# Router inputs turned by the DMA queue and split into fp16 halves, with row scales and normalisation on other engines

### What does this kernel compute?

```python
# x (4096, 256); adj (4096, 4096), sparse, non-negative; 8 experts, top 2, DFF 1024
cur  = layernorm(x)
mask = adj > 0
inc  = adj + mask / sqrt(sum(mask, axis=-1))
x1   = x + (inc @ cur) / sum(inc, axis=-1)          # stage 1
xn   = layernorm(x1)                                # normalised rows
p    = softmax(xn @ router_w.T)                     # 8 logits a row
w, idx = top_k(p, 2);  w = w / (sum(w) + 1e-9)
h    = relu(xn @ w1[e].T + b1[e])                   # stage 2, chosen experts only
out  = x1 + sum_k w_k * (h @ w2[e].T + b2[e])
```

### What was edited?

Of the 16 pairs, the first 14 (ROUTED) are turned by two transposing transfers from the fp16 halves that are stored anyway, and multiplied by fp16 halves of the router; VectorE adds the two halves of the product. The last two keep the old way. The routing of a quad shifts one or two tiles later. ScalarE normalises the rows of pairs 0 to 14 and GpSimd makes their scale and shift; GpSimd also runs the head scale's Newton steps for tiles 2 to 30. The eight scatters of a quad are issued in pieces of 3, 3 and 2 (4 and 4 for the last one) between these steps. The exponentials of the split pairs take the scale of the halves back. Two small tiles move onto buffers that exist.

```diff
+ROUTED = NPAIR - 2
...
@@ sync: store_rows
                 sp.wait_ge(rows_low_ready, p + 1)
+                if p < ROUTED:
+                    wait(sp, logits_ready, p)
+                    for half in range(2):
+                        sp.dma_start_transpose(out=xnT_hl[:, half, :, :], in_=xnt_hl[:, half, :]).then_inc(xnT_in, 16)
                 sp.dma_start(xn_rows[rows, :].rearrange("(u p) d -> p u d", u=2),
...
@@ gpsimd
-            def scatter(q):
+            def scatter(q, first=0, end=8):
...
-            pool.wait_ge(wlow_ready, HE * NCH)
-            for e in range(HE):
-                pool.memset(mark[:, e:e + 1], 0.0).then_inc(w_in[e], W_LOADED * (e + 1))
-            for q in range(EQ):
-                scatter(q)
...
+            def newton_step(y, v, a, y0, scale=1.0):
+
+                then(pool.tensor_scalar(a, y0, -0.5 * scale, None, ALU.mult))
+                then(pool.tensor_tensor(a, a, y0, ALU.mult))
+                then(pool.tensor_tensor(a, a, v, ALU.mult))
+                then(pool.tensor_scalar(a, a, 1.5, None, ALU.add))
+                return pool.tensor_tensor(y, a, y0, ALU.mult)
+
+            def head_scale(t):
+
+                b = slice(t % 2, t % 2 + 1)
+                pool.wait_ge(hscale_ready, t)
+                pool.wait_ge(cnt_root_ready, t + 1)
+                pool.wait_ge(mask_sums_ready, t - 1)
+                newton_step(hscale[:, b], cnt[:, b], cnt_newton[:, b], cnt_root[:, b],
+                            1 / (CUR_UP * ADJ_UP ** 2)).then_inc(hscale_ready, 1)
+
+            def norm_scales(p):
+
+                pool.wait_ge(var_root_ready, p + 1)
+                wait(pool, xn_ready, p)
+                then(newton_step(rs2[:, :], var2[:, :], newton2[:, :], root2[:, :]))
+                then(pool.tensor_scalar(shift2[:, :], mv2[:, :, 0], -1.0, None, ALU.mult))
+                pool.tensor_tensor(shift2[:, :], shift2[:, :], rs2[:, :], ALU.mult).then_inc(rs_ready, 1)
+
+            for t in range(2, NT - 1):
+                head_scale(t)
+                q, r = divmod(t - 8, 4)
+                if 0 <= q < EQ - 1 and r < 3:
+                    scatter(q, 3 * r, min(3 * r + 3, 8))
+                if q == EQ - 1 and r < 2:
+                    scatter(q, 4 * r, 4 * r + 4)
+                if t % 2 == 0:
+                    norm_scales((t - 2) // 2)
...
@@ scalar
+            def norm_rows(p):
+
+                act.wait_ge(rs_ready, p + 1)
+                wait(act, rows_low_ready, p)
+                for u in range(2):
+                    ins = act.activation(xnt[:, u, :], x1t[:, 2 * (p % 2) + u, :], ACT.Identity,
+                                         bias=shift2[:, u:u + 1], scale=rs2[:, u:u + 1])
+                ins.then_inc(xn_ready, 1)
...
                 if t % 2 and t >= 3:
+                    norm_rows((t - 3) // 2)
                     rows_high((t - 3) // 2)
-                if t % 4 == 2 and t >= 6:
-                    exps((t - 6) // 4)
+                if t % 4 == 3 and t >= 7:
+                    exps((t - 7) // 4)
...
-                if t % 2 and t >= 3:
-                    copy_turned((t - 3) // 2)
+                if t == NT - 1:
+                    copy_turned(ROUTED)
...
@@ vector
             def less_max(q):
 
                 dve.wait_ge(logits_ready, 2 * q + 2)
-                then(dve.tensor_reduce(mx[:, :], logits, AX, ALU.max))
-                dve.tensor_tensor(z[:, :, :], logits, by_e(mx[:, :]), ALU.subtract).then_inc(z_ready, 1)
+                of = logits
+                if 2 * q < ROUTED:
+                    of = prob2[:, :, :]
+                    then(dve.tensor_copy(of, logits_hl[:, :, 1, :]))
+                    then(dve.tensor_tensor(of, of, logits_hl[:, :, 0, :], ALU.add))
+                then(dve.tensor_reduce(mx[:, :], of, AX, ALU.max))
+                dve.tensor_tensor(z[:, :, :], of, by_e(mx[:, :]), ALU.subtract).then_inc(z_ready, 1)
...
                 if t % 2 and t >= 3:
                     rows_low((t - 3) // 2)
-                if t % 4 == 2 and t >= 6:
-                    first_choice((t - 6) // 4)
                 if t % 4 == 3 and t >= 7:
-                    second_choice((t - 7) // 4)
+                    first_choice((t - 7) // 4)
                 if t % 4 == 0 and t >= 8:
                     list_places((t - 8) // 4)
-                head_scale(t)
                 residual(t - 1)
...
-                if t % 2 == 0 and t >= 2:
-                    norm_rows((t - 2) // 2)
-                if t % 4 == 1 and t >= 5:
-                    less_max((t - 5) // 4)
+                if t % 4 == 2 and t >= 6:
+                    less_max((t - 6) // 4)
+                if t % 4 == 3 and t >= 7:
+                    second_choice((t - 7) // 4)
...
             make_low(NT - 1, 1)
+            first_choice(NQ - 2)
             head_scale(NT - 1)
...
@@ tensor
+            def split_router(pair, at, quad):
+
+                wait(pe, xnT_in, 32 * (pair + 1))
...
+                for u in range(2):
+                    for k in range(2 * DC):
+                        ins = pe.matmul(logits_hl[:, 2 * at + u, :, :], xnT_hl[:, u, k, :], rw_hl[:, k % DC, :, :],
+                                        start=(k == 0), stop=(k == 2 * DC - 1))
+                ins.then_inc(logits_ready, 1)
...
-                if r == 1 and not first:
-                    turn(2 * q - 1)
-                if r == 3:
+                if r == 3 and last:
                     turn(2 * q)
...
-                if r == 1 and not first:
-                    router(2 * q - 1, 1, q - 1)
-                if r == 3:
+                if r == 0:
+                    split_router(2 * q - 2, 0, q - 1)
+                if r == 2 and not first:
+                    split_router(2 * q - 1, 1, q - 1)
+                if r == 3 and last:
                     router(2 * q, 0, q)
```

More of the change, by code:

```diff
@@ L144, in moe_gnn_kernel @@
         xnt_hl = sb("xnt_hl", [P, 2, 2 * D], F16)
-        xnT = sb("xnT", [P, 2 * D])
+        xnT_hl = sb("xnT_hl", [P, 2, 2 * DC, P], F16)
+        xnT = xnT_hl[:, :, :, :].rearrange("p u k r -> p (u k r)").bitcast(F32)
+        rw_hl = sb("rw_hl", [P, DC, 2, E], F16)
         mask_sums = sb("mask_sums", [P, 2, SX])
@@ L172, in moe_gnn_kernel @@
         rs2 = sb("rs2", [P, 2])
+        shift2 = sb("shift2", [P, 2])
         kv = sb("kv", [P, E])
@@ L201, in moe_gnn_kernel @@
         jump = sb("jump", [P, E])
-        early_past = sb("early_past", [1, EARLY, E])
-        early_jump = sb("early_jump", [1, EARLY, E])
+        early_past = place[0:1, :, :, :].rearrange("p c u e -> p (c u) e")[:, 0:EARLY, :]
+        early_jump = oh[0:1, :, :, :].rearrange("p c u e -> p (c u) e")[:, 0:EARLY, :]
         row0 = sb("row0", [1, TILES])
@@ L237, in moe_gnn_kernel @@
         early_xT = PS[:, 7, :].bitcast(F16)
+        logits_hl = PS[:, 4, 0:8 * E].rearrange("p (u h e) -> p u h e", u=4, h=2)
         logits = PS[:, 6, 0:4 * E].rearrange("p (u e) -> p u e", u=4)
@@ L290, in moe_gnn_kernel @@
         xn_ready = sem("xn_ready")
+        rs_ready = sem("rs_ready")
         rows_high_ready = sem("rows_high_ready")
@@ L294, in moe_gnn_kernel @@
         xnT_ready = sem("xnT_ready")
+        xnT_in = sem("xnT_in")
+        rw_high_ready = sem("rw_high_ready")
+        rw_ready = sem("rw_ready")
         logits_ready = sem("logits_ready")
@@ L317, in moe_gnn_kernel @@
         dve_step = sem("dve_step")
+        pool_step = sem("pool_step")
         def wait(eng, s, value):
@@ L584, in _ @@
-            pool.wait_ge(wlow_ready, HE * NCH)
-            for e in range(HE):
-                pool.memset(mark[:, e:e + 1], 0.0).then_inc(w_in[e], W_LOADED * (e + 1))
-            for q in range(EQ):
-                scatter(q)
+                for i in range(first, end):
+                    c, u = divmod(i, 4)
+                    pool.indirect_dma_start(
+                        table, bass.IndirectOffsetOnAxis(slots[:, c, u:u + 1], 0),
+                        entry[:, c, u, :], None).then_inc(table_put, 16)
@@ new lines, in _, with then @@
+            steps = [0]
+            def then(ins):
+                steps[0] += 1
+                ins.then_inc(pool_step, 1)
+                pool.wait_ge(pool_step, steps[0])
+            def newton_step(y, v, a, y0, scale=1.0):
[4 more added lines that the diff above has]
+                return pool.tensor_tensor(y, a, y0, ALU.mult)
@@ new lines, in _ @@
+            for t in range(2, NT - 1):
[7 more added lines that the diff above has]
+                    norm_scales((t - 2) // 2)
+                if t == HE * NCH + 2:
+                    pool.wait_ge(wlow_ready, HE * NCH)
+                    for e in range(HE):
+                        pool.memset(mark[:, e:e + 1], 0.0).then_inc(w_in[e], W_LOADED * (e + 1))
@@ L735, in rows_high, with router_high @@
                 wait(act, rows_out, 32 * p)
+                wait(act, xnT_in, 32 * min(p, ROUTED))
```

(66 more changed lines are left out.)

### Where does the old version spend its time?

How to read it: one execution, slowest core, us unless ns; L and a number is a source line. 1 busy time by engine, 2 the same in 40 slices (tenths; PEclk the granted TensorE clock), 3 DMA queues, 4 the chain that set the end, 5 groups by cost and what they waited for, 6 DMA issues and landing times.

```text
span 906.2 us, 23595 instructions
## 1 busy us (share of the span) xinstructions
PE 864.2 (95%) x7932; PEld 765.8 (85%) x7933; DVE 740.7 (82%) x1609; ACT 586.8 (65%) x807; POOL 296.8 (33%) x225
## 2 busy tenths in 40 slices
PE   0899999999999999999999899999999999999996
PEld 0688888888888888888888789988888888888785
DVE  7999999999999999999999786765565666556785
ACT  3989999989999999999997333432223332223332
POOL 1000000503105014040051565465555555554532
PEclk9999999999999999999999999999999999999999
DMA  9835757586887886868775962354444444443532
GB/s 339 293 120 193 233 186 243 166 299 221 208 319 221 287 294 169 299 193 279 243 214 191 379 153 39 53 84 79 79 70 79 74 74 78 81 74 58 72 59 31
DMA packets 92194, 154.62 MB, mean 171 GB/s; under 512 B 43712, under 2 KB 69696, under 8 KB 82272
## 3 DMA queue, kind: packets, MB, share of 16 engines
q1 hardware_dynamic: 76368, 134.75, 46.7%
q0 software_dynamic: 15760, 19.02, 12.9%
HBM read 115.33 MB, written 31.19 MB: 162 GB/s over the span
## 4 chain that ended last, share of the span: by engine, by line
PE 67%; DVE 17%; DMA 6%; ACT 4%; issue 4%; SPq 1%; POOL 0%; POOLq 0%; ACTq 0%; DVEq 0%
PE PS L1392 7%; PE PS L1603 7%; PE PS L1424 7%; PE PS L1604 6%; PE PS L1605 6%; PE PS L1411 6%; PE PS L1404 6%; PE PS L1564 6%; PE PS L1565 6%; PE PS L1566 6%; DVE W L935 4%; DMA W<-adj_u 2%; DVE W L960 2%; DVE W L966 2%; PE PS L1554 2%
## 5 line engine op out<-in xcount | busy, mean ns | idle before, releaser
L824 ACT ACTIVATE R<-PS,b 128x256 f32<-128x256 f32 x248 | 104.2, 471 | 209.6 <-PE PS L1566 202.1
L617 POOL DMA_INDIRECT out<-stage,dest x71 | 123.4, 1738 | 148.1 <-DVE stage L1252 90.4
L580 POOL DMA_INDIRECT table<-entry,slots x64 | 92.7, 1448 | 239.5 <-DVE slots L1064 221.7
L1603 PE MATMUL PS<-W,R 128*128 x568 | 154.9, 273 | 0.5 <-DVE R L1216 0.5
L1605 PE MATMUL PS<-W,R 128*128 x568 | 154.8, 273 | 0.0
L1604 PE MATMUL PS<-W,R 128*128 x568 | 154.8, 273 | 0.0
L935 DVE SCALAR_TENSOR_TENSOR W<-W 128x2048 f16<-128x2048 f32 x64 | 145.7, 2284 | 2.0 <-ACT W L690 1.8
L1565 PE MATMUL PS<-R,W 128*128 128x256 f16 x464 | 126.5, 273 | 0.0
L1566 PE MATMUL PS<-R,W 128*128 128x256 f16 x464 | 126.5, 273 | 0.0
L1564 PE MATMUL PS<-R,W 128*128 128x256 f16 x464 | 126.5, 273 | 0.0
L1404 PE MATMUL PS<-R,W 128*128 128x257 f16 x1024 | 122.3, 276 | 3.7 <-ACT R L664 3.7
(11 more groups left out here) (215 smaller groups left out, 1292.3 us busy)
## 6 DMA issues: line engine op xcount, KB each, us to landing
W<-adj_u SPq DMA_DIRECT2D x64, 1024.0 KB, 8.1
stage<-w_all SPq DMA_DIRECT2D x32, 512.0 KB, 5.4
W<-w_split SPq DMA_DIRECT2D x12, 1024.0 KB, 8.5
w_split<-stage_h SPq DMA_DIRECT2D x24, 256.0 KB, 3.1
w_split<-stage_l SPq DMA_DIRECT2D x24, 256.0 KB, 3.4
W<-x SPq DMA_DIRECT2D x4, 1024.0 KB, 9.8
x1t<-x SPq DMA_DIRECT2D x16, 256.0 KB, 2.8
xn_rows<-xnt_hl SPq DMA_DIRECT2D x16, 256.0 KB, 7.1
```

Source lines behind the costliest of these rows:

```text
L617: pool.indirect_dma_start(out, bass.IndirectOffsetOnAxis(dest[b][:, s:s + 1], 0), y_out[b][:, s, :], None, compute_op=ALU.add).then_inc(y_ ...
L1603: pe.matmul(o, hh[b][:, fs], w2h, start=(f == 0), stop=False)
```

### How fast was the old version?

| | |
|---|---|
| median of 3 runs | 909.66 us |
| profiled execution | 907.99 us, its span 906.2 us, clock 0.997 |
| PE, DVE, ACT, POOL busy over the span | 864.2, 740.7, 586.8, 296.8 us |
| 100 to 200 us: PE, DVE, ACT, POOL, DMA share | 99.66, 95.78, 93.05, 14.20, 0.63 |
| 200 to 300 us | 98.66, 96.44, 95.54, 24.83, 0.80 |
| 300 to 400 us | 100.00, 96.79, 93.75, 17.15, 0.78 |
| 600 to 906 us | 297.01, 191.19, 97.14, 153.99, 0.42 |

### Faster or slower?

The edit cost 2.9% of the run time.

The changed kernel takes 935.07 us (932.94 to 936.63, four runs) against 909.65 us for the kernel before; the ratio is 1.029 with a 95% interval of 1.0269 to 1.0312. The profiled execution has a span of 934.9 us against 906.2 us. Stage 2's first expert matmul starts at 540.43 us instead of 510.21 us, 30.2 us later, so the loss arises wholly in stage 1.

The account below looks back on a forecast made before the run. It took TensorE to bound the first stage: 17.5 us removed, 4 us added, about 13.4 us net (896.3 us). Less 2 to 3, 2 and 1 us, it put the gain near 8.7 us: 901 us, range 895.5 to 909.

Parts of the forecast that it names:

- strongest way to a loss: Stage 1: transposing transfers delay adjacency loads every second tile, 1.5 us each over 14 pairs, 914 us; slower by over 0.2%: 0.14.
- TensorE sets the time: First stage: TensorE is busy 99 to 100 of every 100 us, so work leaving its queue leaves the end time.
- 17.5 us of fp32 transposes and router matmuls leave its queue for some 4 us of fp16 matmuls: TensorE over the 14 changed pairs: 1.25 us a pair removed, eight fp16 matmuls added; net gain about 13.4 us.
- VectorE drops work and keeps up: First stage: VectorE loses the row scales' Newton steps and two normalisations, more than 1 us per tile, and keeps up.
- ScalarE gains some 0.2 us per tile, which costs 2 to 3 us: ScalarE gains two row normalisations, loses a 0.59 us copy; the cost falls on about 13 tiles where weight chunks are split.
- Transposing transfers make adjacency loads late, about 2 us: Sync queue: issuing transposing transfers takes 2.5 us per pair ahead of stores and adjacency loads, costing about 2 us.
- A first choice moves ahead of the last tile's scaling, 1 us: End of the first stage: a first choice, about 2 us of VectorE, precedes the last tile's scaling, costing 1 us.
- GpSimd's Newton steps have some 4 us and should fit between the scatters' pieces: First stage: GpSimd has some 4 us for its Newton steps before ScalarE needs them; no cost was subtracted.

### Why was the prediction wrong?

It forecast 901 us (895.5 to 909) and a gain; the kernel became slower, 935.07 us. The main cause: GpSimd's chain of seven small operations that makes a pair's row scale and shift ends 7.1 us after ScalarE's root of the variance is ready, in the mean, where ScalarE, which works in order, asks for it after 4.5 us; ScalarE waits 40.1 us in all, its diagonal for the next tile's scales comes late, and TensorE waits 34.4 us for it. With that chain alone put back on VectorE the kernel took 896.98 us, 37 to 38 us less, and 1.2% less than the kernel before.

Two of the prediction's sums are off by themselves: its terms (13.4, less 2 to 3, less 2, less 1) leave a gain of 7.4 to 8.4 us, not 8.7, and its strongest way to a loss, adjacency loads late by 1.5 us at each of 14 pairs, adds 21 us to the 896.3 it started from and gives 917 us, not 914. Neither decides the outcome.

Point by point:

- *TensorE sets the time, and 17.5 us of fp32 transposes and router matmuls leave its queue for some 4 us of fp16 matmuls.* The sizes were right: the weight loads of a pair's eight new matmuls begin at 291.89 us and those behind them at 292.18 us, 0.29 us as estimated. That what leaves TensorE's queue leaves the time held only with VectorE relieved too (next point); with the row scales off GpSimd the kernel gains 10.5 us of the 13.4 us forecast as the full net gain.
- *VectorE drops work and keeps up.* Right, but its weight was missed. With the router changed and all of VectorE's old work kept, the kernel took 907.44 us against 907.51 us: no gain. VectorE was busy about 96 to 97 of 100 us already before, and with the router changed ScalarE waited 28.3 us for its counts instead of 13.5. The move of the normalisation to ScalarE and of the head scale's Newton steps to GpSimd, taken together, is what lets the saving through: with both, and the row scales on VectorE, 896.98 us.
- *ScalarE gains some 0.2 us per tile, which costs 2 to 3 us.* The size of the work was right: 1.09 us of normalisation a pair for a copy of 0.59 us. With the row scales put back on VectorE, ScalarE at 98.71 of 100 us still kept TensorE full; what its added work cost by itself was not isolated.
- *Transposing transfers make adjacency loads late, about 2 us; as the strongest rival, 1.5 us every second tile.* The small figure was about right, the rival wrong: ScalarE waited 1.6 us for adjacency loads in the changed kernel and 4.7 us with the chain put back, against 2.1 us before. A pair's two issues take 2.52 us of the sync queue in the median, as read from stage 2's.
- *A first choice moves ahead of the last tile's scaling, 1 us.* Not seen: from the last tile's diagonal to stage 2's first expert matmul it is 11.4 us, against 13.0 us before.
- *GpSimd's Newton steps have some 4 us and should fit between the scatters' pieces.* This is the step that failed. The 4 us were about right (4.5 us for the row scales, 4.1 us for the head scale), but no duration was put to a GpSimd operation, and the term stood at nothing in the sum. The head scale does fit, 2.1 us after the root: with it alone back on VectorE the kernel took 942.5 us, 0.99% more. The row scales' chain is longer, seven operations one behind another instead of five, and VectorE's longest operations run beside it. At 0.22 us each (mean of the 178 such operations between 70 and 500 us that last under 0.5 us) and about 0.07 us between two, it would take 2.0 us and fit. But the other 55 operations in that stretch last over 0.5 us and up to 2.29 us. Each begins while a VectorE operation with two inputs in SBUF runs, and ends within 0.1 us of the end of a VectorE operation. The scatters did not leave room either: in three of the 15 pairs GpSimd was still issuing them when the root was ready, the chain began 2.1 to 4.4 us late, and 13.8 of the 40.1 us of waiting lie there.
- *TensorE's clock* was not in the sum. After the stop of 3.5 us before 272.43 us the granted clock fell to 0.50, the lower level, and 32 matmuls of the low pass took 4.90 us instead of 3.68. Over the kernel the busy time of the two passes behind the stops grew from 122.3 + 120.6 to 129.6 + 125.8 us, 12.5 us. This nearly closes the account of stage 1: 33.2 us more waiting for the diagonal (34.4 less 1.2), 12.5 us at the lower clock, less the forecast saving of 13.4 us, together 32.3 us, against 30.2 us measured.

The Trainium skill, SBUF — State Buffer, section Who interferes with whom, states that a VectorE instruction with two SBUF inputs contends with a GpSimd instruction that reads SBUF. The same page, section Summary: rules for kernel authors, states that the second of the two to issue fully blocks until the first finishes. The trace agrees: 2.15 us for a GpSimd operation beside a 2.28 us one of VectorE, against 0.19 us alone. That the port pair is what they share is the page's statement; the runs here show the blocking and its length, not the port.

That the place of the wait matters, with GpSimd's work unchanged, was shown by having ScalarE and VectorE treat the rows later in the tile: the wait for the shift fell from 40.1 to 3.6 us and the kernel took 912.3 us. That single operations are blocked was shown by taking one 128x2 operation off the chain: 10 us less (the ratio to the kernel before went from 1.029 to 1.018), where its own 0.2 us over 15 pairs would be 4 us at most with the gaps. A late start is the smaller part. In the twelve pairs whose chain began within 0.5 us of the root ScalarE waited 26.2 us, and with one operation less the nine such pairs waited 2.0 us together; the other six, with GpSimd still at its scatters, kept 27.0 us. No run moved the scatters alone. Why the kernel with rows treated later still lost some 16 us against the one with row scales on VectorE was not isolated. Stage 2 is untouched: from its first expert matmul to the end it is 394.5 us, against 396.0 before.

### What carries over to other kernels?

Before a chain of small dependent operations goes to GpSimd, count them, look at what VectorE runs beside them and what GpSimd itself is still doing when they are asked for, and price each at up to the full length of a VectorE operation with two SBUF inputs: here 2.2 us instead of 0.2. Such a chain was cheap where VectorE ran short operations beside it (the head scale, 2.1 us with 4.1 us to spend), and dear where an in-order engine asks for it ahead of something the bounding engine needs. There one short operation saved, or the user moved, was worth many times its own length. Where the second busiest engine is busy 97% of the bounding stage, test whether shortening the busiest one yields anything by itself; here it yielded nothing until the second was relieved too.

### What was not expected of the hardware?

- GpSimd's operations on 128x1 or 128x2 values have two prices: 0.19 to 0.25 us, or up to the end of VectorE's operation (medians of 2.18 us for the negative mean and 2.15 us for the last product). Length is not what blocks: beside a VectorE addition of 0.42 us with one input in PSUM, 24 of them took 0.19 to 0.22 us, also with 0.4 us of it still to run, while beside one of 0.48 us with both tensor inputs in SBUF nine took 0.29 to 0.42 us, until it ended. VectorE did not suffer from it: its 128x2048 low halves took 2285 ns in the mean against 2284 ns before.
- With one operation taken off, a chain whose last operation started 0.07 us before a long VectorE operation took 2.9 us, and one whose last operation started 0.08 us after it took 5.1 us, in one and the same execution. Such a loop is very sensitive to small shifts.
- Seven times in the changed kernel TensorE stood for 3.5 to 4.3 us before the matmul that spreads the scales. Six times the granted clock was at 0.50 around the restart or soon behind it, and once, behind 3.50 us before 337.14 us, it stayed at 1.00. Behind three stops of 2.15 us no fall was seen. After the restart at 272.43 us it was back at 1.00 within 5 us. The Trainium skill, TensorE: Matmul & The Clock Gate, section What's actually happening, calls the lower level, 1.2 GHz, the default that activity releases; the trace's 0.50 of the full clock agrees with that level.
